# Experts' sums one tile ahead on ACT, the norm spread over 18 tiles; silu first in the mixer

## The chip, the cores and the metric

The kernel runs on one core of a Trainium2 chip. It has five engines with a queue each: TensorE (PE; PEld is its weight load), VectorE (DVE), ScalarE (ACT), GpSimd (POOL) and SyncE (SP), which here only issues transfers. Each works through its instructions in order and waits on semaphores for the others. The metric is the time of one execution in microseconds; the kernel before took 4078.71 us in the median of three runs (4073.13 to 4078.71).

## The reference, cut to what matters

The input is x, 8 images of 128 channels and 96 x 96 positions. One layer has two halves:

```python
# 1: token mixer on the channel-normed x, along rows and columns, forward and backward
uv = s @ W_in.T + b_in; u, v = split(uv)
u = silu(u); v = silu(conv1d_depthwise(v, 7 taps) + dw_b)
y = layernorm(u * v) * gamma + beta
x = x + 0.25 * (sum over the four directions of y @ W_out.T + b_out)
# 2: experts on every token (position) t = layernorm(x over channels)
p = softmax(t @ router_w + router_b)        # 8 experts
top_p, top_i = top_k(p, 2); top_p /= sum(top_p)
out = x + sum_k top_p[k] * (t @ expert_w[top_i[k]] + expert_b[top_i[k]])
```

## The kernel before, in words

There are three stages, one after the other: the first norm with the projection to u and v (the first 600 us of the trace), the mixer (to about 2280 us) and the experts (to the end).

**Mixer** (`mixer`). The work is cut into 32 half passes: 8 images, rows and columns, two halves of 48 lines. A half pass has 12 slots of 4 lines (`HCH`). In slot s VectorE scales the backward part of the lines of slot s-2 (`lines_out`, L1093), takes statistics of the lines of s (L1079, L1084), POOL adds the two directions (L917) and raises the variances to -1/2 (`power`, L908), and copies one chunk of v to its layout (`v_out`, L901; two chunks in slots 10 and 11). ACT scales the forward part of s-1, four instructions (`scale`, L1018), copies z out of PSUM (`z_out`, L1024) and applies silu to a chunk of u (L1004). In slots 4 to 11 each engine also does two of the 16 groups of the convolution for the next half pass: TensorE (`conv`, L960), ACT's silu out of PSUM (`conv_out`, L1010), VectorE's product with u (`product`, L1072). `conv` of a group waits for the silu two groups before it. TensorE's `turn` (L969) transposes z. The order on each engine is written out in `half_of`.

**Experts** (`experts`). A block is half an image: 4608 tokens, 36 tiles of 128 (`BT`), or 12 chunks of 384 (`KC`); there are 16 blocks. `block_of` writes out one block as 36 slots. In slot s:
- TensorE multiplies tile s with the eight experts' weights, two PSUM pairs of three matmuls of 512 columns each (`expert`, L1366): `pair[0]` holds experts 0 to 3, `pair[1]` experts 4 to 7, both double.
- VectorE multiplies the four results of `pair[0]` with their gates and adds them into `acc` (`gated`, L1658 and three times L1661); ACT does the products of `pair[1]` into `part` (L1467); POOL adds the four parts in two steps (L1529, L1531) and then `acc` into `fin` (L1535).
- After three tiles TensorE turns `fin` (`turn`, L1374) and VectorE adds the residual (`result`, L1669), which SP stores.

Beside this the engines prepare the next block in the same slots (`norm_steps`). Chunk n is at slot n: POOL adds z of rows and columns (`z_sum`, L1511, four slots earlier), ACT rounds it to 16 bits (`z_high`, L1422) and VectorE takes the rest (`z_low`, L1563, two slots earlier), TensorE projects it (`project`, L1313), VectorE adds it to x (`residual`, L1570), TensorE centres it (L1319), ACT copies and squares it (L1427, L1428), TensorE sums the squares (`var`, L1326). In slots 14 to 18 one 1/sqrt of the variances is computed for all tokens (L1580 to L1602, VectorE and ACT). In slots 19 to 31 each chunk is scaled (`spread`, `normal`, L1607), split in two 16 bit parts (`high` L1441 on ACT, `low` L1516 on POOL) and sent through the router (L1355) into `bank[2]`. In slots 31 to 35 VectorE computes the gates from the logits there (`gates_top` to `gates_out`, L1623 to L1651), with one exponential on ACT (L1445). ACT waits for them once, at its first tile of a block.

Before block 0 the slots run without experts (the loops below each `block_of`); POOL's `constants` (L1494 to L1500) come after its twelve `z_sum`.

## Time and profile before

| | |
|---|---|
| runs, median (lowest, highest) | 4078.71 us (4073.13, 4078.71) |
| profiled execution | 4073.54 us, its span 4071.7 us |
| busy PE, PEld | 3061.0 us (75%), 2016.1 us (50%) |
| busy DVE, ACT, POOL | 3283.0 us (81%), 2591.4 us (64%), 2998.3 us (74%) |
| granted TensorE clock, mean | 0.758 of full speed; 0.50 in the mixer |

How to read it: the times of the rows come from one profiled execution. An engine's share of the whole span is a mean over stages with different limits; what decides in a stage is seen in its timeline, where `[0.33 <-ACT sv]` means that the engine stood idle for 0.33 us until that instruction released it. A row with x4 is four instructions, their time from the first start to the last end. Start times of neighbours on one engine can overlap their ends by some 0.1 us, so that the time an instruction takes from its queue is the distance of two starts.

### The profile page before, as it was taken

To read this page: it belongs to the slowest core of one execution; us is meant where nothing else is said; L and a number is where in the kernel's file an instruction comes from. 1 tells how busy PE (TensorE), PEld (TensorE's weight loads), DVE (VectorE), ACT (ScalarE), POOL (GpSimd) and SP (SyncE) were. 2 spreads that over 40 slices of the span, in tenths; PEclk is the share of its full clock that TensorE was granted. 3 is DMA by queue.
4 is the path that set the end of the run, shared out by engine and by line. 5 is a ranking of instruction groups with operands and counts; after the bars stand their busy time and mean duration, and the time that the engine had idled before them with its cause. 6 is when DMAs were issued, how large, how long until landed. Compare 5 with 4: busy or idle time off the path is not lost. (4 is left out here: it accounts for less than half of the span.)

```text
span 4071.7 us, 79074 instructions
## 1 busy us (share of the span) xinstructions
PE 3061.0 (75%) x21582; PEld 2016.1 (50%) x21582; DVE 3283.0 (81%) x7151; ACT 2591.4 (64%) x6555; POOL 2998.3 (74%) x3494
## 2 busy tenths in 40 slices
PE   6699974777777777777777487877777777887777
PEld 3466654666666666666666243333333333433333
DVE  4477764888888888888889588888888888888888
ACT  2366655777777777777777466656555556666665
POOL 1243344888888888888888787778787777777778
PEclk8899996555555555555555689999899999999999
DMA  3477666555555555555553421323122121323110
GB/s 148 121 228 234 200 187 157 147 149 146 149 147 148 147 150 147 149 146 148 147 150 100 170 102 61 117 67 117 60 97 82 63 102 64 117 69 115 61 40 34
DMA packets 710342, 507.44 MB, mean 125 GB/s; under 512 B 374869, under 2 KB 671925, under 8 KB 704694
## 3 DMA queue, kind: packets, MB, share of 16 engines
q1 hardware_dynamic: 709814, 501.50, 41.0%
q8 instruction: 197, 3.23, 0.3%
q14 instruction: 331, 2.71, 0.2%
HBM read 312.17 MB, written 188.77 MB: 123 GB/s over the span
## 5 line engine op out<-in xcount | busy, mean ns | idle before, releaser
L1467 ACT ACTIVATE part<-pair,gate 128x128 f32<-128x128 f32 x2304 | 656.9, 370 | 624.7 <-PE pair L1366 501.4
L960 PE MATMUL pair<-t_w,v_t 55*96 55x96 f32 x8192 | 851.6, 389 | 164.1 <-ACT sv L1010 130.4
L960 PEld LDWEIGHTS pair<-t_w,v_t 55*96 55x96 f32 x8192 | 754.6, 268 | 256.8 <-ACT sv L1010 160.2
L908 POOL TENSOR_TENSOR rstd<-var,mhalf 96x8 f32<-96x8 f32 x384 | 765.4, 1993 | 39.6 <-DVE var L1084 23.8
L1018 ACT ACTIVATE y_t<-y_t,rstd 96x128 f32<-96x128 f32 x1536 | 505.2, 405 | 358.5 <-POOL rstd L908 358.4
L1661 DVE SCALAR_TENSOR_TENSOR acc<-pair,gate,acc 128x128 f32<-128x128 f32 x1728 | 606.2, 351 | 61.6
L1072 DVE TENSOR_TENSOR y_t<-sv,y_t 96x768 f32<-96x768 f32 x512 | 486.9, 968 | 179.8 <-ACT sv L1010 166.7
L969 PE MATMUL bank<-ident,y_t 96*128 96x96 f32 x1536 | 351.0, 382 | 333.2 <-POOL y_t L917 316.1
L1529 POOL TENSOR_TENSOR part<-part 128x256 f32<-128x256 f32 x576 | 431.7, 749 | 193.4 <-ACT part L1467 190.1
L917 POOL TENSOR_TENSOR y_t<-y_t 96x512 f32<-96x512 f32 x384 | 398.3, 1037 | 189.5 <-ACT y_t L1018 99.7
L1366 PE MATMUL pair<-ew_hi,tok_hi 128*128 128x512 f16 x1152 | 458.9, 398 | 104.7 <-DVE acc L1661 103.8
L1079 DVE BATCH_NORM_STATS2 stats<-y_t 96x6 f32<-96x256 f32 x1536 | 534.5, 406 | 0.0
L1366 PE MATMUL pair<-ew_hi,tok_lo 128*128 128x512 f16 x1152 | 458.5, 398 | 0.0
L1366 PE MATMUL pair<-ew_lo,tok_hi 128*128 128x512 f16 x1152 | 457.9, 398 | 0.0
L969 PEld LDWEIGHTS bank<-ident,y_t 96*128 96x128 f32 x1536 | 238.4, 217 | 413.9 <-POOL y_t L917 292.7
L1010 ACT ACTIVATE sv<-pair 96x768 f32<-96x768 f32 x512 | 407.7, 796 | 51.6 <-PE pair L960 51.6
L318 POOL TENSOR_TENSOR h_lo<-hf_n,h_hi 127x384 f16<-127x384 f32 x192 | 181.1, 943 | 347.0 <-ACT h_hi L480 346.6
L1093 DVE TENSOR_TENSOR y_t<-y_t,rstd 96x512 f32<-96x512 f32 x384 | 347.2, 904 | 33.2 <-POOL rstd L908 19.5
L1535 POOL TENSOR_TENSOR fin<-part,acc 128x128 f32<-128x128 f32 x576 | 272.6, 473 | 125.8 <-DVE acc L1661 63.9
L1658 DVE TENSOR_SCALAR acc<-pair,gate 128x128 f32<-128x128 f32 x576 | 199.0, 346 | 173.6 <-PE pair L1366 143.8
L1531 POOL TENSOR_TENSOR part<-part 128x128 f32<-128x128 f32 x576 | 292.2, 507 | 45.2
L901 POOL COPY v_t<-v_s 119x512 f32<-119x512 f32 x384 | 259.9, 686 | 31.6 <-DMA v_s<-v_tokens 31.6
(232 smaller groups left out, 6311.0 us busy)
## 6 DMA issues: line engine op xcount, KB each, us to landing
v_s<-v_tokens SPq DMA_DIRECT2D x768, 96.0 KB
u_s<-u_tokens SPq DMA_DIRECT2D x384, 192.0 KB, 2.6
xc<-in_x SPq DMA_DIRECT2D x32, 1152.0 KB, 6.5
v_tokens<-o_v SPq DMA_DIRECT2D x192, 192.0 KB, 2.5
u_tokens<-o_u SPq DMA_DIRECT2D x192, 192.0 KB, 2.6
z_cols<-zt SPq DMA_DIRECT2D x192, 192.0 KB, 2.7
z_rows<-zt SPq DMA_DIRECT2D x192, 192.0 KB, 2.7
zc<-z_cols SPq DMA_DIRECT2D x8, 4608.0 KB, 13.6
```

Of the source, the lines that this page charges most:

```text
L908: nc.gpsimd.tensor_tensor(rstd[0:LINE, n % 3, :, :], var[0:LINE, n % 3, :, :], mhalf[0:LINE, 0:1].unsqueeze(2).to_broadcast([LINE, CH, 2]) ...
L917: nc.gpsimd.tensor_tensor(y[:, :, :, 0], y[:, :, :, 0], y[:, :, :, 1], ALU.add).then_inc(s_z, 1)
L960: mm = nc.tensor.matmul(out[:, :, c, :], v_t[VR * r:VR * r + VK, k % 2, o, :, c], t_w[VR * r:VR * r + VK, o * CB + c, :].rearrange("p (m d ...
L969: mm = nc.tensor.transpose(bank[n % 4][:, j * LINE:(j + 1) * LINE], y_t[0:LINE, k % 2 * HL + n * CH + j, :, 0], ident[0:LINE, 0:LINE])
L1010: nc.scalar.activation(sv[0:LINE, o % 2, :, :, :].rearrange("p m r k -> p r m k"), pair[o % 2][0:LINE, :, 0:CB * 2 * HL].rearrange("p r (m ...
L1018: ins = nc.scalar.activation(y, y, ACT.Copy, scale=rstd[0:LINE, n % 3, j, 0:1])
L1072: nc.vector.tensor_tensor(y, sv[0:LINE, o % 2, :, :, :].rearrange("p m r (c d) -> p m (r c) d", d=2), u, ALU.mult).then_inc(s_y, 1)
L1079: ins = nc.vector.bn_stats(stats[0:LINE, n % 2, j, :], y_t[0:LINE, k % 2 * HL + n * CH + j, :, :].rearrange("p c d -> p (c d)"))
L1366: mm = nc.tensor.matmul(o, a[:, p, ts], b[:, es, :].rearrange("p e c -> p (e c)"), start=(k == 0), stop=(k == 2))
L1467: last = nc.scalar.activation(part[:, s % PR, e, :], pair[1][:, s % 2, e * C:(e + 1) * C], ACT.Copy, scale=gate[:, p, s, 4 + e:5 + e])
L1529: nc.gpsimd.tensor_tensor(p[:, 0:2, :], p[:, 0:2, :], p[:, 2:4, :], ALU.add).then_inc(s_pl, 1)
L1661: last = nc.vector.scalar_tensor_tensor(out=a, in0=pair[0][:, t % 2, e * C:(e + 1) * C], scalar=gate[:, p, t, e:e + 1], in1=a, op0=ALU.mul ...
```

## The change

In the mixer, ACT does the silu of the first group of a slot before the slot's scalings and the second after them, where both stood behind them. In the experts:
- a tile's work on experts 4 to 7 (TensorE, ACT, POOL's two sums) is done one slot ahead of its work on experts 0 to 3, and tile 0's in the last slot of the block before;
- VectorE starts its sum from POOL's (`in1=part`) and writes `fin`; `acc` and POOL's third sum are gone;
- the twelve chunks of the norm stand at slots -7, -6, -4, -3, -1, 1, 2, 4, 6, 7, 9, 11 (`norm_slot`), those below 0 being slots 29 to 35 of the block before, in place of 0 to 11;
- `z_low` moves from VectorE to POOL;
- ACT copies the logits out of PSUM, the gates are computed from the copy and begin one slot earlier (`GATE0`); the `var` of the block after waits for the copy and no longer for the gates.

```diff
-                        elif not first:
-                            scale(at.then(-1), k - 1, HCH - 1)
+                        if s < FIRST:
+                            if s >= 1:
+                                scale(at, k, s - 1)
+                            elif not first:
+                                scale(at.then(-1), k - 1, HCH - 1)
                         for o in groups_of(s):
                             if ahead >= 1:
                                 conv_out(at.then(1), o)
                             if o % 2 == 0:
+                                scale(at, k, s - 1)
                                 z_out(at, s - ZOUT)
```

```diff
+        FIRST_SLOT = LN_FIRST + ZS
...
-        GATE0 = BT - 5
+        GATE0 = BT - 6
+
+        def norm_slot(n):
+            return LN_FIRST + n * (KC - 1 - LN_FIRST) // (KC - 1)
+
+        def chunks(s, stage):
+            return [n for n in range(KC) if norm_slot(n) + stage == s]
...
                 for b in range(NBL):
+                    if b + 2 < NBL:
+                        next_zr(b + 2, 0)
+                        next_zr(b + 2, 1)
                     if b > 0:
                         store(b - 1, KC - 2)
-                    if b + 2 < NBL:
-                        next_zr(b + 2, 0)
-                    if b > 0:
                         store(b - 1, KC - 1)
                         if b + 1 < NBL:
                             load_x(b + 1, XG - 1)
                     if b + 2 < NBL:
-                        next_zr(b + 2, 1)
+                        next_zr(b + 2, 2)
                     store(b, 0)
                     if b + 2 < NBL:
-                        next_zr(b + 2, 2)
...
                 def var(at, n):
                     if n == 0:
-                        after(pe, s_gate, at(1))
+                        after(pe, s_lc, at(1))
...
-                def expert(at, p, t):
+                def expert(at, p, t, half, free, done):
+                    after(pe, free, at(BT, t - 1))
                     ts = slice(t * 128, (t + 1) * 128)
...
+                    es = slice(half * 4, half * 4 + 4)
+                    for k, (a, b) in enumerate(((tok_hi, ew_hi), (tok_hi, ew_lo), (tok_lo, ew_hi))):
+                        mm = nc.tensor.matmul(pair[half][:, t % 2, :], a[:, p, ts], b[:, es, :].rearrange("p e c -> p (e c)"),
+                                              start=(k == 0), stop=(k == 2))
+                    mm.then_inc(done, 1)
```

```diff
+                    for n in chunks(s, PJ):
+                        project(at, n)
+                    for n in chunks(s, CE):
+                        centre(at, p, n)
+                    for n in chunks(s, VA):
+                        var(at, n)
...
-                        expert(at, p, s)
+                        if s < BT - 1:
+                            expert(at, p, s + 1, 1, s_part, s_eb)
+                        elif ahead >= 1:
+                            expert(at.then(1), (k + 1) % 2, 0, 1, s_part, s_eb)
+                        expert(at, p, s, 0, s_fin, s_ea)
...
+                        if ahead >= 2:
+                            norm_steps(at.then(2), k % 2, s - BT)
+
+                for s in range(FIRST_SLOT, BT):
                     norm_steps(At(0, 0), 0, s)
+                    norm_steps(At(0, 1), 1, s - BT)
+                expert(At(0, 0), 0, 0, 1, s_part, s_eb)
...
+                def logits_out(at):
+                    act.wait_ge(s_lg, at(KC, KC))
+                    after(act, s_gate, at(1))
+                    nc.scalar.activation(logits[:, :, :].rearrange("p t e -> p (t e)"), bank[2][:, 0:BT * E], ACT.Copy
+                                         ).then_inc(s_lc, 1)
+
...
+                    if s == GATE0:
+                        logits_out(at)
                     if s == GATE0 + 2:
...
+                def gated(at, p, t):
+                    if t == 0:
+                        act.wait_ge(s_gate, at(1, 1))
+                    act.wait_ge(s_eb, at(BT, t + 1))
+                    after(act, s_fin, at(BT, t + 1 - PR))
...
+                        if s < BT - 1:
+                            gated(at, p, s + 1)
+                        elif ahead >= 1:
+                            gated(at.then(1), (k + 1) % 2, 0)
```

```diff
+                def z_low(at, n):
+                    pool.wait_ge(s_zh, at(KC, n + 1))
+                    nc.gpsimd.tensor_tensor(z_lo[:, n % ZR, :], zr[:, n, :], z_hi[:, n % ZR, :], ALU.subtract
+                                            ).then_inc(s_zl, 1)
...
+                def norm_steps(at, h, p, s):
+                    for n in chunks(s, ZS):
+                        z_sum(at, h, n)
+                    for n in chunks(s, ZH):
+                        z_low(at, n)
                     for n in range(KC):
                         if spread_slot(n) + 1 == s:
                             low(at, p, n)
 
+                def part_sum(at, t):
+                    pool.wait_ge(s_part, at(BT, t + 1))
+                    p = part[:, t % PR, :, :]
+                    nc.gpsimd.tensor_tensor(p[:, 0:2, :], p[:, 0:2, :], p[:, 2:4, :], ALU.add).then_inc(s_pl, 1)
+                    pool.wait_ge(s_pl, at(BT, t + 1))
+                    nc.gpsimd.tensor_tensor(p[:, 0, :], p[:, 0, :], p[:, 1, :], ALU.add).then_inc(s_sum, 1)
+
...
+                        if s < BT - 1:
+                            part_sum(at, s + 1)
+                        elif ahead >= 1:
+                            part_sum(at.then(1), 0)
...
+                            norm_steps(at.then(1), (k + 1) % BPI, (k + 1) % 2, s)
+                        if ahead >= 2:
+                            norm_steps(at.then(2), k % BPI, k % 2, s - BT)
+
+                for s in range(FIRST_SLOT, BT):
+                    norm_steps(At(0, 0), 0, 0, s)
+                    if s == norm_slot(KC - 1) + ZS:
                         constants()
-                    norm_steps(At(0, 0), 0, s)
-                    if s - ZS >= BT:
-                        z_sum(At(0, 1), 1, s - ZS - BT)
+                    norm_steps(At(0, 1), 1, 1, s - BT)
+                part_sum(At(0, 0), 0)
```

```diff
+                    dve.wait_ge(s_sum, at(BT, t + 1))
+                    after(dve, s_tr, at(KC, t // TPC + 1 - FR // TPC))
+                    f = fin[:, t % FR, :]
+                    for e in range(4):
+                        if e > 0:
+                            dve.wait_ge(s_gs, at(3 * BT, 3 * t + e))
+                        last = nc.vector.scalar_tensor_tensor(out=f, in0=pair[0][:, t % 2, e * C:(e + 1) * C],
+                                                              scalar=gate[:, p, t, e:e + 1],
+                                                              in1=f if e > 0 else part[:, t % PR, 0, :],
                                                               op0=ALU.mult, op1=ALU.add)
-                        last.then_inc(s_gs if e < 3 else s_acc, 1)
+                        last.then_inc(s_gs if e < 3 else s_fin, 1)
...
 LEAD = 3
+LN_FIRST = -7
 LN_STEPS = 8
```

ACT's queue in the mixer, one slot with two groups, before; `sv` is the silu of a group, `y_t<-y_t,rstd` the scalings, `zt` the copy of z, `y_t<-u_s` the silu of u:

```order
L1004 ACTIVATE y_t<-u_s 96x512
L1015 REGISTER_ALU
L1018 ACTIVATE y_t<-y_t,rstd 96x128 x4
L1008 REGISTER_ALU
L1010 ACTIVATE sv<-pair 96x2x48x8
L1024 ACTIVATE zt<-bank 128x384
L1008 REGISTER_ALU
L1010 ACTIVATE sv<-pair 96x2x48x8
L1004 ACTIVATE y_t<-u_s 96x512
```

and now:

```order
L1004 ACTIVATE y_t<-u_s 96x512
L1008 REGISTER_ALU
L1010 ACTIVATE sv<-pair 96x2x48x8
L1015 REGISTER_ALU
L1018 ACTIVATE y_t<-y_t,rstd 96x128 x4
L1024 ACTIVATE zt<-bank 128x384
L1008 REGISTER_ALU
L1010 ACTIVATE sv<-pair 96x2x48x8
L1004 ACTIVATE y_t<-u_s 96x512
```

The first `sv` of the slot now stands ahead of the scalings, the second where it was.

POOL's queue at the entry of the experts, before (`tok_hi` and `tok_lo` here are the memsets of the constants):

```order
L1511 TENSOR_TENSOR zr<-zr,zc 128x384 x12
L1494 MEMSET rs 128x288
L1496 MEMSET order 128x1 x8
L1498 MEMSET tok_hi 32x9216
L1500 MEMSET tok_lo 32x9216
L1516 TENSOR_TENSOR tok_lo<-hf_b,tok_hi 127x384 x12
L1511 TENSOR_TENSOR zr<-zr,zc 128x384 x4
```

and now, from the last but one `z_lo` on:

```order
L1545 TENSOR_TENSOR z_lo<-zr,z_hi 128x384
L1540 TENSOR_TENSOR zr<-zr,zc 128x384
L1545 TENSOR_TENSOR z_lo<-zr,z_hi 128x384
L1523 MEMSET rs 128x288
L1525 MEMSET order 128x1 x8
L1527 MEMSET tok_hi 32x9216
L1529 MEMSET tok_lo 32x9216
L1545 TENSOR_TENSOR z_lo<-zr,z_hi 128x384
L1550 TENSOR_TENSOR tok_lo<-hf_b,tok_hi 127x384 x8
```

The `z_lo` of the last chunk now stands behind the memsets. Two sums of the next block's z come between the last four `tok_lo`, and one `z_lo` (outside the piece shown).

POOL's queue in slots 26 and 27 of a block, before:

```order
L1529 TENSOR_TENSOR part<-part 128x256
L1531 TENSOR_TENSOR part<-part 128x128
L1535 TENSOR_TENSOR fin<-part,acc 128x128
L1516 TENSOR_TENSOR tok_lo<-hf_b,tok_hi 127x384 x2
L1529 TENSOR_TENSOR part<-part 128x256
L1531 TENSOR_TENSOR part<-part 128x128
L1535 TENSOR_TENSOR fin<-part,acc 128x128
L1516 TENSOR_TENSOR tok_lo<-hf_b,tok_hi 127x384
```

and now, in the same slots:

```order
L1565 TENSOR_TENSOR part<-part 128x256
L1567 TENSOR_TENSOR part<-part 128x128
L1550 TENSOR_TENSOR tok_lo<-hf_b,tok_hi 127x384 x2
L1540 TENSOR_TENSOR zr<-zr,zc 128x384
L1565 TENSOR_TENSOR part<-part 128x256
L1567 TENSOR_TENSOR part<-part 128x128
L1550 TENSOR_TENSOR tok_lo<-hf_b,tok_hi 127x384
L1545 TENSOR_TENSOR z_lo<-zr,z_hi 128x384
```

A tile has two sums in place of three; sums of z and `z_lo` of the block after the next stand among the `tok_lo` of the next.

## Rows read from the trace of the kernel before

**Rows 1.** Windows view: us, busy time by engine (count), clock, DMA share, GB/s

```profile
1400.00:1600.00 200.00, 145.43 (x1212) 123.77 (x1212) 178.65 (x352) 151.13 (x348) 172.40 (x143) 0.50 0.54 147
2700.00:2900.00 200.00, 158.83 (x872) 77.89 (x871) 167.44 (x410) 122.04 (x365) 158.73 (x246) 0.94 0.26 90
```

**Rows 2.** Timeline, VectorE in a mixer half: start, us, instruction [idle <-releaser]

```profile
1502.44 0.68 DVE L1093 TENSOR_TENSOR y_t<-y_t,rstd 96x512 f32<-96x512 f32 x1
...
1504.83 1.81 DVE L1072 TENSOR_TENSOR y_t<-sv,y_t 96x768 f32<-96x768 f32 x2
...
1509.37 2.02 DVE L1072 TENSOR_TENSOR y_t<-sv,y_t 96x768 f32<-96x768 f32 x2 [0.33 <-ACT sv L1010]
...
1529.14 0.68 DVE L1093 TENSOR_TENSOR y_t<-y_t,rstd 96x512 f32<-96x512 f32 x1
...
1552.98 2.02 DVE L1072 TENSOR_TENSOR y_t<-sv,y_t 96x768 f32<-96x768 f32 x2 [2.62 <-ACT sv L1010]
```

**Rows 3.** Timeline, ACT's scalings in the same stretch of the mixer

```profile
1507.31 1.33 ACT L1018 ACTIVATE y_t<-y_t,rstd 96x128 f32<-96x128 f32 x4 [1.14 <-POOL rstd L908]
...
1550.95 1.31 ACT L1018 ACTIVATE y_t<-y_t,rstd 96x128 f32<-96x128 f32 x4 [1.39 <-POOL rstd L908]
```

**Rows 4.** L1651, the last gate operation: ns, first and last start

```profile
L1651 DVE TENSOR_TENSOR gate<-gate,m x16: 457/458/460, 2358.6 to 4002.9; 128x288 f32<-128x288 f32 x16
```

**Rows 5.** Groups by line: engine, operation, count, busy us, mean ns, idle before

```profile
L1467 ACT ACTIVATE part<-pair,gate 128x128 f32<-128x128 f32 x2304 | 656.9, 370 | 624.7 <-PE pair L1366 501.4 <-DVE gate L1651 112.1 <-POOL fin L1535 7.8
L1661 DVE SCALAR_TENSOR_TENSOR acc<-pair,gate,acc 128x128 f32<-128x128 f32 x1728 | 606.2, 351 | 61.6
...
L1535 POOL TENSOR_TENSOR fin<-part,acc 128x128 f32<-128x128 f32 x576 | 272.6, 473 | 125.8 <-DVE acc L1661 63.9 <-issue 14.6 <-POOL part L1531 12.4
...
L1511 POOL TENSOR_TENSOR zr<-zr,zc 128x384 f32<-128x384 f32 x192 | 241.1, 1259 | 19.5 <-DMA zr<-z_rows 19.5
...
L1516 POOL TENSOR_TENSOR tok_lo<-hf_b,tok_hi 127x384 f16<-127x384 f32 x192 | 173.0, 914 | 9.4 <-ACT tok_hi L1441 9.4
...
L1570 DVE SCALAR_TENSOR_TENSOR x<-bank,scales,x 128x384 f32<-128x384 f32 x192 | 117.4, 611 | 16.4 <-PE bank L1313 15.9
```

**Rows 6.** Timeline, TensorE in tiles 2 to 5 of an experts block

```profile
3021.55 0.63 PE L1366 MATMUL pair<-ew_lo,tok_hi 128*128 128x512 f16 x1
...
3028.39 0.38 PE L1366 MATMUL pair<-ew_hi,tok_hi 128*128 128x512 f16 x1
...
3029.68 0.33 PE L1313 MATMUL bank<-z_hi,wout_hi 128*128 128x384 f16 x1
...
3031.46 0.38 PE L1366 MATMUL pair<-ew_hi,tok_hi 128*128 128x512 f16 x1
```

**Rows 7.** Timeline, VectorE in that block: gates, rstd's end, next gates

```profile
3015.35 0.46 DVE L1651 TENSOR_TENSOR gate<-gate,m 128x288 f32<-128x288 f32 x1
...
3072.73 0.49 DVE L1602 CAST vparts_b<-rest 32x384 bf16<-32x384 f32 x1
...
3106.23 0.45 DVE L1623 TENSOR_REDUCE m<-bank 128x36 f32<-128x288 f32 x1
```

**Rows 8.** Timeline, POOL, first sums of two tiles without norm work between

```profile
3105.36 0.73 POOL L1529 TENSOR_TENSOR part<-part 128x256 f32<-128x256 f32 x1
...
3107.12 0.73 POOL L1529 TENSOR_TENSOR part<-part 128x256 f32<-128x256 f32 x1
```

**Rows 9.** Timeline, POOL's power in the mixer

```profile
1504.99 2.29 POOL L908 TENSOR_TENSOR rstd<-var,mhalf 96x8 f32<-96x8 f32 x1
...
1509.12 1.64 POOL L908 TENSOR_TENSOR rstd<-var,mhalf 96x8 f32<-96x8 f32 x1
```

**Rows 10.** Instructions of L1563, z_lo on VectorE: ns min/median/max

```profile
L1563 DVE TENSOR_TENSOR z_lo<-zr,z_hi x192: 544/809/1530, 2298.7 to 3928.8; 128x384 f16<-128x384 f32 x192
```

**Rows 11.** Timeline, entry of the experts: first memset, the last project

```profile
2313.51 7.77 POOL L1498 MEMSET tok_hi<- 32x9216 f16 x1
...
2323.93 0.33 PE L1313 MATMUL bank<-z_hi,wout_hi 128*128 128x384 f16 x1
```

109 lines of the change are left out of this document (27 added, 82 removed).

## The prediction

> **What bounds the kernel now.** I read the windows view first, then the waits, then one half of the mixer and one block of the experts, instruction by instruction. The windows say that no engine is full: in the mixer VectorE is 89% busy with TensorE at half clock throughout, in the experts VectorE is 84%, TensorE and POOL 79%, at a clock of 0.94 [rows 1]. So the time lies in stretches, each with a limit of its own.
>
> Mixer (32 halves of 12 slots each; 52.5 us from 1502.44 to the end of the pair at 1552.98 in the half shown [rows 2], which crosses the end of the loop, and by my estimate some 2.5 less in the others; slots 4 to 11 also carry two conv groups of the next half). In slots 5 to 11 VectorE is the limit: `lines_out` of slot 5 starts at 1502.44 and that of slot 11 at 1529.14, 4.45 us a slot, and in every second slot its two products (1.81 us where nothing holds them) start 0.33 us late and take 2.02 us, since each waits for ACT's silu [rows 2]. ACT's silu is late because it stands behind the four scalings, and these wait 1.14 us for POOL's power [rows 3]. At slot 4 the same queue costs more: products wait 2.62 us [rows 2], since the first silu stands behind a scaling that starts only at 1550.95 [rows 3].
>
> Experts (16 blocks of 36 tiles). The gates of successive blocks are (4002.9 - 2358.6)/15 = 109.6 us apart [rows 4], and ACT waits 112.1 us in all for them [rows 5]. Within a block I see four stretches. (a) Tiles 0 to 11, TensorE's: 3.07 us from one tile to the next, of which 1.29 for the experts and 1.78 for a chunk of the next block's norm, no gap between [rows 6]. (b) Tiles 12 to 18, VectorE's, with the rstd chain; a and b end 57.4 us after the gates (3015.81 to 3073.22) [rows 7]. (c) Tiles 19 to 30, POOL's: one tile's three sums take 1.76 us [rows 8] and a chunk's tok_lo 0.91 [rows 5]; 33.0 us to the first gate operation [rows 7]. (d) The gate chain, VectorE's: the remaining 109.6 - 90.4 = 19.2 us.
>
> **The change part by part.**
> Mixer. The silu of the even group moves ahead of the scaling, nothing is added. In slots 6, 8 and 10 the late start (0.33) and the gap within the pair (2.02 - 1.81 = 0.21) go: 3 x 0.54 = 1.6 us. Slot 11 has a smaller one, 0.4. In slot 4 the first product starts 2 us earlier, but the second silu still stands behind the scaling (1550.95 + 1.3, then z's copy 0.4 and the silu 0.8, ends 1553.4), so the pair ends at 1554.35 instead of 1555.0: 0.65 us. Together 2.65 us a half on VectorE. What is late next is POOL: its power takes 2.29 us where `lines_out` follows the products without a gap and 1.64 where a gap lets it through [rows 9], and in slots 10 and 11 it lays out two chunks of v instead of one. I take 0.5 us back for that: 2.1 us x 31 halves that carry conv groups = 65 us. Bounds: only slot 4's 0.65 x 31 = 20, and all of it, 82.
>
> Experts, a block in the steady state.
> (a) The 12 chunks now begin in the last seven tiles of the block before (29, 30, 32, 33, 35), so tiles 0 to 11 hold 7 instead of 12: TensorE loses 5 x 1.78 = 8.9 us and needs some 29 for the stretch. POOL is next: a tile now costs it 1.76 less the third sum (0.47 with its hand-over about 0.53) = 1.23, and tiles 0 to 7 hold five z sums of 1.26 and five z_lo, which no row shows on POOL; tok_lo, the same shape and operation there, takes 0.91 [rows 5]. That is 9.8 + 6.3 + 4.6 = 20.7 us against TensorE's 19.2. I give 1.5 us back: 7.4 saved.
> (b) Four fused multiply-adds (0.35 us each [rows 5]) in place of a multiply of the same size and three: nothing. VectorE's added wait for POOL's part sum is hidden as ACT and POOL work one tile ahead. What queues behind it is the whole gate chain; if the cover goes it costs at most ACT's 1.1 (four copies of 0.37 less their overlap [rows 5]) + POOL's 1.2 us a tile.
> (c) POOL per tile 0.53 less, over 10 tiles 5.3; but three z sums and two z_lo (3.8 + 1.8) come into this stretch: even. The gate chain starts one tile earlier, minus 2.6, with a result and the logits' copy before it, plus 1.1: 1.5 saved.
> (d) Three residual adds (0.61 each, [rows 5]) come into the chain and two z_lo (0.81 median [rows 10]) leave it; three gate operations now read the logits from where ACT put them, as z_lo reads its inputs, and z_lo's own times spread by 1.0 us beside POOL [rows 10]: a third of that each, 1.0 in all (bounds 0 and 3). +1.2. The jump to the next block's tile 0: gates, ACT 1.1, POOL 1.2 = 2.5 us with hand-overs against 2.1 of work on tile 35: +0.4.
> Sum: -7.4 - 1.5 + 1.2 + 0.4 = -7.3 us, x 15 = -110. z_lo leaves VectorE (12 a block, 0.54 to 1.53 us each [rows 10]), which I price at nothing beyond (d), as VectorE is not the limit in (a). Bounds: -3 a block if POOL keeps the five z sums and z_lo of (a) exposed; -12 if every stretch runs at its limit.
>
> Entry of the experts. The order of POOL puts the last chunk's z_lo behind the two memsets (7.77 us each [rows 11]), where z_lo used to be on VectorE. The last project ran at 2323.9, with the memsets from 2313.5 beside it [rows 11]. Now POOL has 12 z sums and 11 z_lo before the memsets, 12 x 1.26 + 11 x 0.91 = 25.1 us instead of 15.1, so they start 10 us later, near 2323.5, and end 15.5 us after that, at 2339; with the z_lo of 0.9 behind them the last project starts near 2340, 16 us late. I take 15, as the sums may run closer together. Two z sums and a z_lo come ahead of the last tok_lo: 3.4. Three residuals and the logits' copy: 2. Together +20; bounds 14 and 25.
> Tail: the last block has no norm; 36 tiles at POOL's 1.76 become VectorE's 1.67 (four at 0.35 with hand-overs, 1.49, and a third of a result of 0.55): -3, and the first tile's hand-over +1: -2.
>
> Sum: 65 + 110 + 2 - 20 = 157 us less. The profiled execution took 4073.5 us (span 4071.7 and 1.8 around it), 0.13% below the runs' median of 4078.7, inside their spread. 4073.5 - 157 = 3916.5, so **3916 us**.
>
> **Two rules weighed.** z_lo on VectorE takes 0.54 us at its fastest and up to 1.53 [rows 10], so something beside it holds it. The Trainium skill (SBUF — State Buffer, "Who interferes with whom") says that a VectorE operation with two SBUF inputs and a GpSimd one that reads SBUF exclude each other, and one with at most one SBUF input does not. By that rule the spread of z_lo is POOL's doing (the rows agree), and it speaks against one edit: three gate operations that read PSUM now read two SBUF inputs. If each met a z sum from its start, they would lose 3 x 1.26 = 3.8 us a block where the sum has 1.0, and the time would be 3916 + 2.8 x 15 = 3958, which lies in the range. TensorE's 512-column matmul takes 0.63 us at the clock's low level after a stall and 0.38 at the high one [rows 6]. The Trainium skill (TensorE: Matmul & The Clock Gate, "The HAM clock gate") says that the clock follows how busy the engine has been; it speaks against thinning out stretch (a), and is the last rival.
>
> **The rivals.**
> 1. POOL takes over in the experts. For it: 79% busy now, it gains z_lo and loses one sum, and two engines exclude each other on such operations. Against: by count it loses 36 x 0.53 = 19 us a block and gains 12 x 0.91 = 11. Then -3 a block: 4073.5 - 65 + 20 - 45 - 2 = 3982.
> 2. POOL takes over in the mixer: gain 20 instead of 65, so 3962. For it: power grows by 0.65 us each time it loses its gap [rows 9]. Against: at 2.29 the power leaves 1.8 us of a slot of 4.1 for the line sum and the copy of v.
> 3. More gain: each stretch at its limit and all 2.65 us in the mixer, 4073.5 - 82 - 180 + 14 - 3 = 3822; halfway 3869.
> 4. Slower: the low clock in stretch (a). TensorE had no gap there and now has some. If all of it ran at the low level, its 29 us would be 58: +29 x 15 = 435, 4351 us; half of it, 4134. It decides against the change from 157/435 = 36% of that stretch. Against: it must still be busy over 80% there, and the experts as a whole run at 0.94 with 79% busy [rows 1].
> 5. The change does not do what it says: the chunks moved into the gate chain hold TensorE in order behind VectorE, the experts' matmuls queue behind them, and (a) only moves to (d). Then the blocks gain nothing and the mixer remains: 4073.5 - 65 + 20 = 4028.
>
> **How the numbers follow.** Forecast (3885 to 3945) 0.50; rival 1 0.14; rival 2 0.12; rival 3 0.16; rival 4 0.03; rival 5 0.05. Range 3845 to 3990 leaves out rivals 4 and 5 and the far half of 3. About 0.2% (8 us) is what a measurement can tell from no change. Faster: all but rival 4, and some of what I don't see: 0.95; same 0.02; slower 0.03.
>
> **What would show it.** Mixer: halves 2.1 us shorter, the products' wait for the silu gone, power at 2.3 everywhere. Experts: gates 102.3 us apart; ACT's wait for the gates down to some us a block but still there; TensorE's stretch of 3.07 us tiles replaced by 2.4 us ones; first gates near 2358.6 - 65 + 20 = 2314. The forecast is wrong if the blocks stay above 106, if the mixer's halves get less than 1 us shorter, or if 0.63 us matmuls appear in tiles 0 to 11.

## The result and the profile after

The changed kernel takes 4053.0 us in the median of five runs (4039.3 to 4053.9), against 4075.6 before on the same chip: ratio 0.9936, 95% interval 0.9918 to 0.9954. That is 0.64% faster. I had forecast 3916 with a range from 3845 to 3990: the sign was right, the gain was 23 us where I had 157.

Four distances between starts in the two profiled executions (spans 4071.7 and 4051.2 us) say where:

| | before | after | change | forecast |
|---|---|---|---|---|
| start of the trace to the mixer's last `lines_out` | 2274.7 | 2237.7 | -37.0 | -65 |
| from there to the first gates | 83.9 | 114.5 | +30.6 | +20 |
| first gates to the sixteenth | 1644.3 | 1634.0 | -10.3 | -110 |
| from there to the end | 68.8 | 65.0 | -3.8 | -2 |

The row of the gates that answers to [rows 4], in the view of one line's instructions (ns, then first and last start):

```profile
L1682 DVE TENSOR_TENSOR gate<-gate,m x16: 457/458/459, 2352.2 to 3986.2; 128x288 f32<-128x288 f32 x16
```

In the first row the first stage is 2.1 us longer in this execution, so the mixer itself gave 39. Of the 10.3 us of the blocks, 8.1 are the last period, in which no norm runs (106.1 to 98.0); the first got 3.3 longer (105.3 to 108.6). A block in the middle went from 110.3 to 109.8. So the experts' part bought nothing where I expected most.

The windows that answer to [rows 1], us and busy time by PE, PEld, DVE, ACT and POOL, clock, DMA share, GB/s:

```profile
1400.00:1600.00 200.00, 145.79 (x1242) 125.30 (x1242) 183.44 (x359) 155.48 (x360) 189.93 (x147) 0.50 0.55 152
2700.00:2900.00 200.00, 157.89 (x842) 77.00 (x841) 150.78 (x386) 119.33 (x355) 140.34 (x196) 0.91 0.25 86
```

In the mixer POOL is the fullest engine now (190 of 200 us, 172 before). In the experts VectorE lost 17 us of work and POOL 18, TensorE is as busy as it was, and yet no time came off: engines with less to do and the same period are waiting for each other. The page's costliest groups (busy us, mean ns, idle before and its releaser) show who for whom:

```profile
L1492 ACT ACTIVATE part<-pair,gate 128x128 f32<-128x128 f32 x2304 | 656.8, 372 | 410.8 <-PE pair L1374 379.3
...
L1565 POOL TENSOR_TENSOR part<-part 128x256 f32<-128x256 f32 x576 | 424.6, 737 | 450.6 <-ACT part L1492 448.1
...
L1693 DVE SCALAR_TENSOR_TENSOR fin<-pair,gate,part 128x128 f32<-128x128 f32 x576 | 199.1, 346 | 328.4 <-PE pair L1374 221.6
```

ACT's 112 us of waiting for the gates [rows 5] are 12 (six times), as meant. But VectorE stands 328 us before the first sum of a tile, and its releaser is TensorE.

To place this, I took the starts of VectorE's first sum of each tile, in the mean of twelve blocks from the third on:

| us, tiles | 0 to 12 | 12 to 19 | 19 to 24 | 24 to 29 | 29 to 36 | block |
|---|---|---|---|---|---|---|
| before | 38.8 | 18.5 | 11.4 | 14.7 | 26.9 | 110.3 |
| after | 30.6 | 20.2 | 12.3 | 15.3 | 31.5 | 109.8 |

The first stretch gave the 8 us that it should; every later stretch gave some back.

**Gate chain.** VectorE's timeline in slots 30 and 31 of one block, after (start, us, instruction):

```profile
2991.06 0.44 DVE L1654 TENSOR_REDUCE m<-logits 128x36 f32<-128x288 f32 x1
2991.54 1.03 DVE L1655 TENSOR_TENSOR dl<-logits,m 128x288 f32<-128x288 f32 x1
2992.49 0.97 DVE L1656 TENSOR_TENSOR oh<-logits,m 128x288 f32<-128x288 f32 x1
2993.50 0.59 DVE L1657 TENSOR_TENSOR oh<-oh,order 128x288 f32<-128x288 f32 x1
2994.21 0.62 DVE L1601 SCALAR_TENSOR_TENSOR x<-bank,scales,x 128x384 f32<-128x384 f32 x1
```

and TensorE's beside it:

```profile
2991.28 0.63 PE L1374 MATMUL pair<-ew_hi,tok_lo 128*128 128x512 f16 x1
2994.88 0.91 PE L1329 MATMUL bank<-x,centre_w 128*128 128x384 f32 x2 [2.97 <-DVE x L1601]
2995.63 1.44 PE L1336 MATMUL bank<-sq_b,var_sel 128*96 128x384 f32 x2
2996.87 0.63 PE L1374 MATMUL pair<-ew_hi,tok_hi 128*128 128x512 f16 x1
...
3007.89 0.91 PE L1329 MATMUL bank<-x,centre_w 128*128 128x384 f32 x2 [2.10 <-DVE x L1601]
```

The residual add (L1601) of a moved chunk stands behind four gate operations. TensorE's `centre` waits 2.97 us for it, and the experts' matmuls stand behind `centre`; three slots later the same costs 2.10.

**Mixer.** VectorE in slots 10 to 0 of a half, after, which answers to [rows 2]:

```profile
1456.38 0.68 DVE L1095 TENSOR_TENSOR y_t<-y_t,rstd 96x512 f32<-96x512 f32 x1
...
1458.76 2.23 DVE L1074 TENSOR_TENSOR y_t<-sv,y_t 96x768 f32<-96x768 f32 x2
1460.91 0.68 DVE L1095 TENSOR_TENSOR y_t<-y_t,rstd 96x512 f32<-96x512 f32 x1
...
1464.94 1.27 DVE L1074 TENSOR_TENSOR y_t<-sv,y_t 96x768 f32<-96x768 f32 x1 [0.56 <-ACT sv L1010]
1466.14 0.68 DVE L1095 TENSOR_TENSOR y_t<-y_t,rstd 96x512 f32<-96x512 f32 x1
...
1468.67 0.68 DVE L1095 TENSOR_TENSOR y_t<-y_t,rstd 96x512 f32<-96x512 f32 x1
```

From one `lines_out` to the next: 4.53 (slot 10), 5.23 (slot 11), 2.53 (slot 0). POOL's timeline in slot 10, before:

```profile
1475.33 1.04 POOL L917 TENSOR_TENSOR y_t<-y_t 96x512 f32<-96x512 f32 x1
1476.31 1.16 POOL L901 COPY v_t<-v_s 119x512 f32<-119x512 f32 x2
1477.44 2.35 POOL L908 TENSOR_TENSOR rstd<-var,mhalf 96x8 f32<-96x8 f32 x1
```

and after:

```profile
1457.23 1.04 POOL L917 TENSOR_TENSOR y_t<-y_t 96x512 f32<-96x512 f32 x1
1458.21 1.97 POOL L901 COPY v_t<-v_s 119x512 f32<-119x512 f32 x2
1460.14 2.35 POOL L908 TENSOR_TENSOR rstd<-var,mhalf 96x8 f32<-96x8 f32 x1
```

The two copies of v used to run in the gap that the late silu left before VectorE's products (1.16 us). Now the products (1458.76) start in the middle of them: the copies take 1.97 us, and the products 2.23 where a pair that nothing holds takes 1.81. In slot 11 the delay reaches ACT as well, since its scalings wait for the power that POOL does behind the copies, and the second silu stands behind the scalings:

```profile
1462.52 1.32 ACT L1018 ACTIVATE y_t<-y_t,rstd 96x128 f32<-96x128 f32 x4 [1.76 <-POOL rstd L908]
```

That is where VectorE's wait of 0.56 us for `sv` in slot 11 comes from.

**Entry.** The changed kernel, POOL and TensorE:

```profile
2278.24 0.91 POOL L1545 TENSOR_TENSOR z_lo<-zr,z_hi 128x384 f16<-128x384 f32 x1 [3.98 <-ACT z_hi L1438]
...
2299.72 7.77 POOL L1529 MEMSET tok_lo<- 32x9216 f16 x1
2307.57 0.91 POOL L1545 TENSOR_TENSOR z_lo<-zr,z_hi 128x384 f16<-128x384 f32 x1
...
2308.63 0.48 PE L1323 MATMUL bank<-z_hi,wout_hi 128*128 128x384 f16 x1 [13.05 <-POOL z_lo L1545]
```

The last project waits 13.05 us for the `z_lo` behind the memsets, as forecast. Not forecast: POOL's z_lo waits for ACT's z_hi (3.98 us at one, 7.8 in all). ACT's queue shows why: the z_hi stands behind the centred copy and the square of an earlier chunk, and the copy waits for TensorE:

```profile
2276.70 0.58 ACT L1443 ACTIVATE xc_b<-bank,proj_c 128x384 f32<-128x384 f32 x1 [1.06 <-PE bank L1329]
2277.18 0.57 ACT L1444 ACTIVATE sq_b<-bank,proj_c 128x384 f32<-128x384 f32 x1
2277.64 0.93 ACT L1438 ACTIVATE z_hi<-zr 128x384 f16<-128x384 f32 x2
```

### The profile page after: what moved, and what is told of

It is laid out like the page before. It is cut to its first block and busy times, and to the rows that moved or that the text cites. A ratio compares the mean times of both kernels' runs of the same rounds, so it can differ in the third digit from the quotient of the medians.

```text
span 4051.2 us, 77074 instructions
## 1 busy us (share of the span) xinstructions
PE 3086.0 (76%) x21582; PEld 2024.2 (50%) x21582; DVE 3149.3 (78%) x6959; ACT 2604.1 (64%) x6571; POOL 2958.0 (73%) x3110
## 5 line engine op out<-in xcount | busy, mean ns | idle before, releaser
L960 PE MATMUL pair<-t_w,v_t 55*96 55x96 f32 x8192 | 812.6, 385 | 66.7 <-POOL v_t L901 34.2
L908 POOL TENSOR_TENSOR rstd<-var,mhalf 96x8 f32<-96x8 f32 x384 | 806.9, 2101 | 33.5 <-DVE var L1086 15.2
L1693 DVE SCALAR_TENSOR_TENSOR fin<-pair,gate,fin 128x128 f32<-128x128 f32 x1728 | 606.3, 351 | 61.7
L1374 PE MATMUL pair<-ew_hi,tok_hi 128*128 128x512 f16 x1152 | 474.5, 412 | 11.8 <-DVE fin L1693 8.1
L1374 PE MATMUL pair<-ew_lo,tok_hi 128*128 128x512 f16 x1152 | 473.1, 411 | 0.0
L1374 PE MATMUL pair<-ew_hi,tok_lo 128*128 128x512 f16 x1152 | 470.4, 408 | 0.0
L1693 DVE SCALAR_TENSOR_TENSOR fin<-pair,gate,part 128x128 f32<-128x128 f32 x576 | 199.1, 346 | 328.4 <-PE pair L1374 221.6
L1010 ACT ACTIVATE sv<-pair 96x768 f32<-96x768 f32 x512 | 406.6, 794 | 18.5 <-PE pair L960 10.2
L901 POOL COPY v_t<-v_s 119x512 f32<-119x512 f32 x384 | 307.4, 809 | 30.5 <-DMA v_s<-v_tokens 30.5
L1567 POOL TENSOR_TENSOR part<-part 128x128 f32<-128x128 f32 x576 | 265.4, 461 | 45.2
L1004 ACT ACTIVATE y_t<-u_s 96x512 f32<-96x512 f32 x384 | 255.0, 666 | 23.5 <-DMA u_s<-u_tokens 23.4
```

Source lines behind the costliest of these rows:

```text
L908: nc.gpsimd.tensor_tensor(rstd[0:LINE, n % 3, :, :], var[0:LINE, n % 3, :, :], mhalf[0:LINE, 0:1].unsqueeze(2).to_broadcast([LINE, CH, 2]) ...
L960: mm = nc.tensor.matmul(out[:, :, c, :], v_t[VR * r:VR * r + VK, k % 2, o, :, c], t_w[VR * r:VR * r + VK, o * CB + c, :].rearrange("p (m d ...
L1010: nc.scalar.activation(sv[0:LINE, o % 2, :, :, :].rearrange("p m r k -> p r m k"), pair[o % 2][0:LINE, :, 0:CB * 2 * HL].rearrange("p r (m ...
L1374: mm = nc.tensor.matmul(pair[half][:, t % 2, :], a[:, p, ts], b[:, es, :].rearrange("p e c -> p (e c)"), start=(k == 0), stop=(k == 2))
L1693: last = nc.vector.scalar_tensor_tensor(out=f, in0=pair[0][:, t % 2, e * C:(e + 1) * C], scalar=gate[:, p, t, e:e + 1], in1=f if e > 0 els ...
```

## The experiments

Theory: the mixer's gain is real and alone; in the experts, chunks in the gate chain hold TensorE behind VectorE (rival 5), and the entry pays for the memsets. Rivals: POOL, or the lead of half a tile, lengthens the blocks. Times are medians of four executions (two for the last kernel, five for the changed one); the kernel before took 4071 to 4076 us beside them. The table gives the same stretches; "entry" is from the mixer's last `lines_out` to the first gates' end.

| kernel | time | 0-12 | 12-19 | 19-24 | 24-29 | 29-36 | block | entry |
|---|---|---|---|---|---|---|---|---|
| before | 4075 | 38.8 | 18.5 | 11.4 | 14.7 | 26.9 | 110.3 | 84.3 |
| changed | 4053.0 | 30.6 | 20.2 | 12.3 | 15.3 | 31.5 | 109.8 | 115.0 |
| mixer only | 4034.9 | 38.8 | 18.5 | 11.5 | 14.8 | 26.8 | 110.3 | 84.3 |
| R: residual first | 4010.2 | 30.7 | 19.8 | 12.4 | 15.1 | 29.1 | 107.1 | 116.1 |
| C: constants first | 4027.9 | 30.6 | 20.4 | 12.2 | 15.3 | 31.1 | 109.6 | 102.4 |
| chunks at 0 to 11 | 4015.7 | 39.2 | 20.7 | 12.3 | 11.9 | 24.0 | 108.0 | 104.3 |
| R+C | 3996.3 | 30.7 | 19.6 | 12.6 | 14.9 | 29.1 | 106.9 | 102.7 |
| R+C, own half first | 4038.5 | 30.9 | 20.6 | 13.0 | 15.3 | 29.3 | 109.2 | 102.4 |
| R+C, three copies of v in slot 4 | 4006.4 | 30.8 | 19.4 | 12.4 | 14.7 | 29.2 | 106.4 | 103.2 |
| M: R+C, chunks from -3 | 3984.5 | 34.5 | 20.2 | 12.4 | 11.9 | 27.2 | 106.2 | 95.3 |
| M, z_lo on VectorE | 4008.8 | 34.8 | 20.0 | 12.3 | 12.0 | 28.7 | 107.8 | 95.3 |
| M, no lead of half a tile | 4366.9 | 42.3 | 24.6 | 18.0 | 15.9 | 28.8 | 129.7 | 96.7 |
| M, slack in the chain | 3997.7 | 35.9 | 19.5 | 11.8 | 11.9 | 28.3 | 107.4 | 93.8 |
| V: M, copies of v moved | 3953.2 | 34.3 | 20.1 | 12.5 | 11.9 | 27.2 | 106.0 | 95.6 |
| V, square first on ACT | 3955.5 | 34.2 | 19.7 | 12.4 | 12.0 | 27.6 | 105.9 | 95.6 |
| V, `acc` back | 4003.8 | 36.1 | 19.7 | 12.4 | 13.0 | 27.7 | 109.0 | 95.6 |
| V, `acc`, own half first | 3983.0 | 35.8 | 18.4 | 11.6 | 14.0 | 28.1 | 107.8 | 95.3 |

**1. The mixer's part alone.** The change's first diff on the kernel before.

> The kernel before with the mixer's part of the change alone. In the changed kernel the start of the last line scaling on VectorE came at 2237.7 us in place of 2274.7, with the first stage ending 2 us later, so its halves are 1.0 us shorter (49.9 to 48.9) or 1.8 (52.4 to 50.6, where the loop ends), where I had forecast 2.1. Theory M: the mixer is a stage of its own and its gain is this, whatever the experts do: time 4075 - 38 = 4037, with the slots unchanged against the changed kernel (slots 5 to 9 at 4.13 us, slot 11 at 5.23). Then the experts' part alone is worth +16 us, a loss. Rival: something of the mixer's gain or the experts' loss comes from the two together (the start of the experts, transfers): then this kernel gains clearly less than 38 us, and takes 4050 to 4065.

4034.9 us (ratio 0.9900, interval 0.9884 to 0.9917): 40.6 us, the blocks and the entry to 0.1 us as before. The mixer is a stage by itself, and by difference the experts' part of the change was a loss of 18 us (4053.0 against 4034.9).

**2. Residual ahead of the gate operations (R).** On VectorE:

```diff
+                        if ahead >= 2:
+                            norm_steps(at.then(2), k % 2, s - BT)
                         if ahead >= 1:
                             norm_steps(at.then(1), (k + 1) % 2, s)
-                        if ahead >= 2:
-                            norm_steps(at.then(2), k % 2, s - BT)
```

> The changed kernel, with one edit: on VectorE, in slots 29 to 35, the residual add of the chunk moved there stands ahead of the slot's gate operations, where it stood behind them. In the changed kernel tiles 29 to 33 take 18.5 us in place of 12.4 before. Theory A: TensorE waits there in order, at `centre`, for the residual add that stands behind three or four gate operations (3.1 us at one tile, 2.1 at another), and the experts' matmuls queue behind it. Then the stretch goes back to some 14 us, the blocks from 109.8 to about 106, and the time to 4053 - 4 x 14 = 3997, between 3985 and 4015. Rival B: POOL is what holds the chunks there (its z_lo came 0.5 to 1.6 us late for the project), or the low clock (matmuls of 0.63 us in that stretch) that any gap brings: then the stretch stays above 17 us and the time above 4035.

4010.2 us: 43 off, within the time that theory A gave. But tiles 29 to 33 stayed above 17 us (18.5 to 17.6), as rival B had it, and not near 14; more came off tiles 33 to 36 (13.0 to 11.4). So the place of the residual add is 2.8 us a block of the loss, and something else holds these tiles too. POOL in slot 29 of this kernel:

```profile
3074.31 0.91 POOL L1550 TENSOR_TENSOR tok_lo<-hf_b,tok_hi 127x384 f16<-127x384 f32 x1
3075.18 1.20 POOL L1540 TENSOR_TENSOR zr<-zr,zc 128x384 f32<-128x384 f32 x1
3076.33 0.92 POOL L1545 TENSOR_TENSOR z_lo<-zr,z_hi 128x384 f16<-128x384 f32 x1
3077.20 0.73 POOL L1565 TENSOR_TENSOR part<-part 128x256 f32<-128x256 f32 x1
```

and VectorE, which waits for that sum:

```profile
3074.45 0.35 DVE L1693 SCALAR_TENSOR_TENSOR fin<-pair,gate,part 128x128 f32<-128x128 f32 x1 [1.45 <-POOL part L1567]
...
3078.56 0.35 DVE L1693 SCALAR_TENSOR_TENSOR fin<-pair,gate,part 128x128 f32<-128x128 f32 x1 [2.08 <-POOL part L1567]
```

A `tok_lo`, a sum of z and a `z_lo` (3.0 us) between two tiles' sums is more than the slot holds. The low clock alone does not explain the stretch: here the share of its 512-column matmuls that took over 0.6 us falls from 29 to 15%, but in experiment 4, without chunks in the gate chain, it is 24% and the stretch is at its shortest.

**3. Constants first (C).** `constants()` ahead of POOL's loop, in its 19.7 us wait for the first z.

> The changed kernel, with POOL's constants (memsets, 16.3 us) ahead of its first sum of z, in the 19.7 us in which POOL waits for the first z to land. Theory: the last project, which ran at 2308.6, runs some 16 us earlier, since the last z_lo stood behind the memsets and nothing else did; the first gates come 15 to 16 us earlier, and the blocks are as they were: 4053 - 16 = 4037, between 4033 and 4041. Rival: the entry is bound by the chain of ACT's z_hi, POOL's z_lo and TensorE, which POOL waited for four times (7.8 us in all), and the transfers that now run beside memsets: then less than 8 us comes off, 4045 or more.

4027.9 us: 25 off in the medians, 9 more than the theory gave. The two profiled executions differ by 18.4, of which the entry is 12.6 (115.0 to 102.4), the blocks 1.5 and the time up to the mixer's last `lines_out` 4.3, which the edit does not touch. The twelfth project starts 59.5 us after that `lines_out`, 71.0 in the changed kernel, 49.2 before: the memsets were 12 of 22, and 10 are something else.

**4. The chunks back at 0 to 11.** `LN_FIRST = 0`.

> The changed kernel with the twelve chunks of the norm back at slots 0 to 11, as before; everything else (the half tile ahead, z_lo on POOL, POOL's two sums, the logits' copy, the gate chain one slot earlier) stays. Theory A (the chunks moved into the gate chain give back there what they take from tiles 0 to 11): tiles 0 to 12 go from 30.6 us to some 38, tiles 29 to 33 from 18.5 to 13, and the blocks take 110 to 112 us; with the entry some 5 us shorter, since no part of the block after's norm stands in it, the time is 4045 to 4085. Rival C (the long gate chain comes from the half tile ahead or from the logits' copy, not from the chunks): tiles 29 to 33 stay above 17 us while tiles 0 to 12 lose their 8, the blocks take 117 or more and the time is above 4140.

4015.7 us, 37 *faster* than the changed kernel and 30 below theory A's range: its mechanism, with more given back than it said (blocks of 108.0 for 110 to 112, an entry 10.7 shorter for 5). Spreading the chunks took 8.6 us from tiles 0 to 12 and gave 3.4 back in 24 to 29 and 7.5 in 29 to 36: as it stood, it was a loss of 1.8 us a block. Here one chunk goes in each slot, and the first ten projects at the entry start 2.3 us apart (26.6 to 47.2 us after the last `lines_out`), in the changed kernel 2.9 (25.6 to 51.8). With twelve chunks over 18 slots the lead of `LEAD` = 3 slots is at times a lead of two chunks, and ACT's z_hi stands behind the centred copy of the chunk ahead, which waits for TensorE (the rows under Entry). That is how I read most of the other 10 us; no run isolates it.

**5. Both edits (R+C).**

> The changed kernel with both edits: the residual add ahead of the gate operations, and POOL's constants ahead of its sums. The first alone took 43 us off the changed kernel (4053 to 4010), the second 25 (4053 to 4028), of which 12.6 in the trace lie in the entry. If the two are independent (one is in the blocks, the other in the entry), the time is 4010 - 13 to 25, so 3985 to 3997. If less than 8 us comes off 4010, the entry waits for something that the first edit has made late (the residual adds ahead of the first gates). This kernel is also what the other three of this call are compared with.

3996.3 us, 14 below R: they add up (the four executions lie between 3987 and 4011).

**6. A tile's own half first on TensorE.** The two `expert` calls of a slot exchanged.

> Both edits, and on TensorE the matmuls of experts 0 to 3 of tile s ahead of those of experts 4 to 7 of tile s+1, where they stood behind them. With the chunks back at slots 0 to 11 tiles 12 to 24 still took 33.0 us in place of 29.8 before. Theory H: wherever TensorE is held by the norm's chain (the turns of the rstd, the spreads) VectorE waits 0.64 us more for its half, since the next tile's other half stands ahead of it; with the order turned tiles 12 to 24 lose 1 to 3 us a block, and the time falls by 15 to 45 us against the kernel with both edits. Rival: ACT's and POOL's half then comes late in its turn (a hand-over of ACT 1.1, POOL 1.2 us a tile), and VectorE waits for POOL's sum instead: no gain, or a loss of up to 30 us, with POOL as the releaser of VectorE's first sum of a tile.

4038.5 us, 42 slower: the rival, by more than its 30. VectorE's first sum of a tile now waits most for POOL (the row of the profile's page):

```profile
L1692 DVE SCALAR_TENSOR_TENSOR fin<-pair,gate,part 128x128 f32<-128x128 f32 x576 | 199.9, 347 | 301.8 <-POOL part L1567 126.9
```

**7. Chunks from slot -3 on (M).** `LN_FIRST = -3`.

> Both edits, with the twelve chunks at slots -3, -2, -1, 0, 2, 3, 4, 5, 7, 8, 9, 11: three in place of five of them within the gate chain of the block before, and none of their sums of z ahead of slot 29. Moving five chunks took 8.5 us from tiles 0 to 12 (39.2 to 30.7) and gave 3.2 us back at tiles 24 to 29, where POOL's sums of z and z_lo stand among its tok_lo (11.9 to 15.1), and 5.1 at tiles 29 to 36 (24.0 to 29.1). Theory P (each chunk in tiles 0 to 12 costs TensorE 1.7 us, and one within the gate chain 1.0 us of VectorE; ahead of slot 29 POOL is the limit): tiles 0 to 12 take 34.0, 24 to 29 take 12, 29 to 36 take 27, the blocks 105.8 in place of 107.1, and the time is 15 to 25 us below the kernel with both edits. Rival: the chunks at three slots in a row (33 to 35) hold TensorE as they did before, or tiles 24 to 29 are long for another reason: no gain or a loss.

3984.5 us. The stretches came as theory P priced them (34.5, 11.9, 27.2), the block at 106.2 for 105.8, the time 12 lower for 15 to 25.

**8. Three copies of v in slot 4.**

```diff
-            return range(0) if s < 2 else range(s - 2, s - 1) if s < HCH - 2 else range(2 * s - HCH, 2 * s - HCH + 2)
+            return range(0) if s < 2 else range(s - 2, s - 1) if s < 4 else range(2, 5) if s == 4 else range(s, s + 1)
```

> Both edits, and in the mixer three chunks of v laid out in slot 4 and one in each of slots 5 to 11, in place of one in slots 4 to 9 and two in slots 10 and 11. In the changed kernel slot 10 takes 4.53 us, slot 11 5.23 and the next 2.53, where 4.12, 4.12 and 2.2 would do; the two copies take 1.97 us there in place of 1.17 before, and run beside VectorE's products. Theory V: POOL is the limit in slots 10 and 11 (line sum 1.04, copies 1.97, power 2.35), so slots 10 and 11 go to some 4.13 and the next to 2.2 (1.8 us), slot 4 gets 0.5 longer as POOL has 0.7 us free there and two more copies of 0.6: 1.3 us a half, 40 us below the kernel with both edits. Rival: slot 4's longer power delays ACT's scalings, the second silu and with it the convolution of the next groups, and slot 4 grows by 1 us or more; or the copies meet the products in every slot: 0 to 10 us.

4006.4 us, no gain over 3996.3: the rival. Slots 10, 11 and 0 lost 1.7 us (from 4.53, 5.65, 2.47 to 4.12, 4.68, 2.13, means over the halves), but slots 4 and 5 took it all (6.93 to 7.14, 4.12 to 5.60).

**9. z_lo back on VectorE.**

> The kernel with both edits and the chunks from slot -3 on (3984.5 us), with z_lo back on VectorE, behind the residual add of its slot. My prediction priced the move of z_lo to POOL at nothing for VectorE and at 0.91 us each for POOL. Theory Z1: the move helps in the blocks, since each z_lo in the gate chain (five of the twelve now stand in slots 31 to 35) costs VectorE 0.6 to 0.8 us there, where VectorE is the limit, 3 to 4 us a block, and hurts only at the entry, where POOL does the sums of z and z_lo in turn (31.2 us in place of 16.0): 15 x 3.5 = 52 more in the blocks and some 8 to 10 less in the entry, so 4020 to 4035. Rival Z2: POOL is the engine that matters (it holds the operations of VectorE with two inputs back, and hands its sums to VectorE), so the blocks get no longer or shorter, and the time falls by the entry's 8 to 10 us or more: 3975 or less.

4008.8 us, 24 slower: theory Z1 for the blocks (1.6 us longer, of it 1.5 in tiles 29 to 36), half its size. The entry stays at 95.3, where both theories had 8 to 10 less: it does not matter there who makes z_lo.

**10. Two copies of v in slot 4, two in slot 11 (V).**

```diff
+            return range(0) if s < 2 else range(s - 2, s - 1) if s < 4 else range(2, 4) if s == 4 else range(s - 1, s) if s < 11 else range(10, 12)
```

> The same kernel (3984.5 us), and in the mixer two chunks of v in slot 4 and one in each slot from 5 to 10, two in slot 11. With three in slot 4 and one in slots 5 to 11 the slots 10, 11 and the next lost 1.8 us, but slots 4 and 5 took 1.7 more, so that nothing was gained. Theory V2: slot 4 had 0.7 us of POOL free and takes one more copy of 0.6 at no cost, a second one not; then slot 10 goes from 4.53 to 4.12, slot 11 stays near 5.2, slots 4 and 5 as in the changed kernel: 0.4 to 0.5 us a half, 12 to 15 us. Rival: POOL's work in slots 4 to 11 (line sums, copies and powers) is the limit of the mixer as a whole now, and a copy costs its time wherever it stands: no gain, within 4 us.

3953.2 us (ratio 0.9701, interval 0.9683 to 0.9718), 31 below M, twice what theory V2 gave. Slot 10 went to 4.12 as said, and slot 11 from 5.65 to 5.05, where I had no change: 1.0 us a half. As I read it, POOL no longer comes into slot 11 late. One copy fitted in slot 4 at no cost, the second of the run before did not. This is the best kernel of the study, 2.5% below the changed one.

**11. No lead of half a tile.** `expert(at, p, s, 1, ...)` ahead of `expert(at, p, s, 0, ...)`, ACT and POOL in the tile's own slot.

> The same kernel (3984.5 us), with the half of experts 4 to 7 in the tile's own slot on TensorE, ACT and POOL, ahead of the other half on TensorE, no longer one tile ahead. VectorE's first sum of a tile then waits for ACT (1.14 us) and POOL (1.2) behind TensorE's first half. Theory: where TensorE runs ahead (tiles 0 to 12) its two buffers hide that; wherever it was held, and all through the gate chain, VectorE waits some 1.8 us for POOL's sum, in some ten to twenty tiles a block: 15 x 18 to 36 us more, 4250 to 4500. Rival: TensorE's double pairs give VectorE the sums early enough nearly everywhere, and the lead of a tile was worth less than 3 us a block: below 4030.

4366.9 us: to the fused sum on VectorE the lead is worth 24 us a block; without it the first sum of a tile waits 647 us in all (272 in M).

**12. Slack in the rstd chain.** Its steps at slots 12, 13, 13, 15, 17, 19 in place of 14, 15, 15, 17, 18, 19; chunks at -3 to 7 and 9.

> The same kernel (3984.5 us), with the chunks at slots -3 to 7 and 9 (the last two slots earlier than now), the chain of the rstd starting in slot 12 and 13 in place of 14 and 15, with TensorE's turn of it in slot 15 (now 17), VectorE's split in slot 17 (now 18) and the spreads from slot 19 as now. So every step that TensorE has in the chain is asked for at least a slot after what it waits for was queued. Theory R: tiles 12 to 24 are 2.8 us longer than before (32.6 to 29.8) because TensorE is held in the chain, in order, with both halves of its tiles behind it, the half of the next tile ahead of the one VectorE waits for, at the low clock after it (16 to 20% of its matmuls there at 0.63 us, none before in tiles 12 to 19). Then tiles 12 to 24 lose 2 to 4 us, tiles 0 to 12 gain at most 0.5, and the time is 25 to 50 us lower. Rival: that stretch is bound by what VectorE and POOL do there, and it stays within 1 us; then tiles 0 to 12, with their twelve chunks' parts closer together, get longer by about what comes off behind them, and the time stays within 8 us.

3997.7 us. Tiles 12 to 24 lost 1.3 us, less than theory R gave, and tiles 0 to 12 and 29 to 36 took 2.5: slower by 13 us.

**13. `acc` and POOL's third sum back, the lead kept.**

> The best kernel so far (3953.2 us: both edits, the chunks from slot -3 on, the copies of v moved), with VectorE's sum as before the change: a multiply and three fused additions into `acc`, and POOL's third sum of `part` and `acc` into `fin`; the half of experts 4 to 7 stays one tile ahead. Theory F: tiles 12 to 24 (32.5 us against 29.8 before the change, in every kernel with the fused sum) are longer because VectorE, which waited for TensorE alone, now waits for ACT's and POOL's half as well; without it they go to some 30, and tiles 24 to 29, where POOL is the limit, from 11.9 to 14.5, and 29 to 36 rise by the third sums (0.5 us a tile beside a full VectorE, hidden or not): net within 0 to +3 us a block, 3950 to 4000. Rival G: the length of tiles 12 to 24 comes from TensorE's order alone (the half of the next tile ahead of the one VectorE wants, 0.64 us each time it was held): then they stay at 32 or more, and the blocks take 3 us or more longer, 3995 or above.

4003.8 us. Tiles 12 to 24 took 32.1 us (32.6 in V) and the blocks 3.0 more: rival G, and theory F falls. The fused sum is worth those 3.0 us a block, 1.8 of them in tiles 0 to 12 and 1.1 in tiles 24 to 29. VectorE at tiles 18 and 20 of a block, waiting for TensorE:

```profile
3009.10 0.35 DVE L1697 TENSOR_SCALAR acc<-pair,gate 128x128 f32<-128x128 f32 x1 [1.80 <-PE pair L1376]
...
3017.62 0.35 DVE L1697 TENSOR_SCALAR acc<-pair,gate 128x128 f32<-128x128 f32 x1 [1.01 <-PE pair L1376]
```

**14. The square ahead of the gates' wait on ACT**, in the last slot of a block.

> The same best kernel (3953.2 us), and on ACT, in the last slot of a block alone, the centred copy and the square of the chunk ahead of the next block's tile 0, which waits for the gates. Theory: TensorE's `var` waits for that square (ACT reached it at 3044.4 us in the trace, 1.1 us late, behind the four copies of tile 0) and tile 1's and tile 0's matmuls stand behind it in order, for which VectorE waits 2.6 us at tile 0. So about 1.1 us a block goes: 15 x 1.1 = 16, 3937. Rival: POOL's sum of tile 0 comes 1.1 us later in its turn and VectorE waits for that: no change, 3949 to 3957.

3955.5 us, no change: the rival's figure, and its reason too. The 2.6 us of the theory were read at a jump where the hardware loop over two blocks ends. VectorE waited as long there before the change: 2.5 to 2.7 us, and 2.4 to 3.1 in the changed kernel, at tile 0 of blocks 3, 5, 7, 9 and 11 (the first is 0). At the jumps inside the loop's body it waited 0 us before, and 0.7 to 1.2 in the changed kernel. There the wait rose with this edit from 0.1 us (0.7 at one) to between 0.8 and 1.8, and it ends when POOL's sum of the tile does, though the profile names no releaser ("issue"):

```profile
2731.05 0.46 POOL L1567 TENSOR_TENSOR part<-part 128x128 f32<-128x128 f32 x1
...
2731.60 0.35 DVE L1692 SCALAR_TENSOR_TENSOR fin<-pair,gate,part 128x128 f32<-128x128 f32 x1 [0.84 <-issue]
```

**15. `acc` back and the own half first.**

> The kernel with VectorE's sum independent of POOL (`acc` and POOL's third sum back, 4003.8 us), and on TensorE the tile's own half ahead of the next tile's other half. There tiles 12 to 24 took 32.1 us, with VectorE waiting 1.8 us for TensorE at tile 18 and 1.0 at tile 20, each behind a stop of TensorE in the rstd chain. Theory G: it is the next tile's half that stands ahead of VectorE's own behind each stop; now that VectorE waits for nothing else, tiles 12 to 24 take 30.5 us or less (29.8 before the change). Rival: TensorE's stops themselves are longer (later steps of the chain, the low clock after them): they stay above 31.5.

3983.0 us, 21 less. Tiles 12 to 24 took 30.0 us, 29.8 before the change: theory G. The same two tiles start without a wait:

```profile
3001.76 0.34 DVE L1697 TENSOR_SCALAR acc<-pair,gate 128x128 f32<-128x128 f32 x1
...
3009.74 0.34 DVE L1697 TENSOR_SCALAR acc<-pair,gate 128x128 f32<-128x128 f32 x1
```

Of TensorE's 512-column matmuls in tiles 12 to 19 none took over 0.6 us here or before the change, 10 to 24% in the kernels with the next tile's half first. So the order is shown to be the cause, but not how much of it is the half that stands ahead and how much the low clock that goes with it. And the order can be turned only together with `acc`: with the fused sum (experiment 6) tiles 12 to 24 took 33.6 us, as VectorE waited for POOL.

## Why the prediction was wrong, step by step

Most of the miss is in the blocks: -7.3 us each in the forecast, -0.5 in the middle. Stretch (a) came 0.8 better than forecast, and (b) 2.7, (c) 2.0 and (d) 3.0 worse.

- **Mixer, -65: measured -37 (-1.2 us a half).** The gains of slots 4, 6 and 8 came as priced, or more (0.68, 0.61, 0.61 for 0.65, 0.54, 0.54). The term that failed is "I take 0.5 us back for that", POOL with its two copies: it measured 1.7 (slot 10 short of its gain by 0.4, slot 11 0.6 longer where it should be 0.4 shorter, slot 0 0.3 longer). I had the place and the engine, but priced the copies by their time in the gap that the edit removed. Experiment 10 shows it by its cure. Rival 2 named the engine, and its gain of 20 us was too small.
- **(a), -7.4: measured -8.2.** Right. TensorE stayed the limit, busy 30.0 of 30.7 us in tiles 0 to 12 of a block (35.7 of 38.4 before).
- **(b), 0: measured +2.7 over tiles 12 to 24.** I looked at VectorE's instructions and at ACT's and POOL's lead, and not at what the lead puts in TensorE's queue: 0.64 us of matmuls for the next tile ahead of those VectorE waits for, behind each stop of TensorE in the rstd chain (experiment 15).
- **(c), -1.5: tiles 24 to 29 +0.5.** Without the moved chunks 2.8 us came off these five tiles (11.9 in experiment 4), of which the third sum is only 1.1 (13.0 with it, experiment 13) where I had 0.53 a tile, and the sums of z and z_lo that come in took 3.4, on a shorter stretch than I had spread them over. "Even" was the sum over (c), but the load falls on five slots.
- **(d), +1.2 and +0.4 for the jump: tiles 29 to 36 +4.6.** This is the largest of the steps that failed: "three residual adds (0.61 each)" counted what they take on VectorE and not where they stand. TensorE waits in order behind them; putting them ahead of the gate operations gave 2.8 us a block back (experiments 2 and 5). Rival 5 named this wait, and I gave it 5%; its outcome for the blocks came true, but its one cause is 2.8 us a block of a miss of 6.8.
- **Contention in the gate chain, +1.0: measured nothing in the sum.** See the last section.
- **Entry, +20: measured +30.6.** The routers' 3.4 came as said (from 12.5 us between the first spread and the last router to 15.8). The memsets' 15 measured 12; 10 more came in the row of projects, and the last router to the gates took 5.6 longer for my 2.
- **Tail, -2: measured -3.8.** The right sign, at nearly twice the size.
- **Rival 4.** No matmul of 0.63 us appears in tiles 0 to 12 (7% before). The low level came elsewhere: from 0 to 21% of these matmuls in tiles 12 to 19, from 12 to 29% in tiles 29 to 36.

The measured terms make 37 + 10 + 4 - 31 = 20 us, the difference of the two spans. What stays open: what the rest of (d) is once the residual adds stand ahead (tiles 29 to 36 take 29.1 us, 26.9 before; POOL's work between two sums is seen there, but not tested), what the low clock alone costs, and whether the uneven chunks are all of the entry's 10 us (argued from ACT's rows).

## What to carry to other kernels

When work moves into another stretch, follow each engine's queue there in order and ask who waits behind the moved instruction: what it costs is less its own time than the place where it stands. A gap on one engine may be the room in which another works at full speed; if an edit closes it, price that work by its time beside a neighbour. When half of a change gains and half loses, run each half alone first.

## What the runs showed of the hardware

The gate operation that subtracts the maximum took 458 ns from the PSUM bank in every block; from ACT's copy in SBUF it took 1.02 to 1.03 us in fourteen blocks, beside a `z_lo` that POOL had begun 0.2 us earlier, 0.46 in the last, where POOL has no norm work, and this in the first, where POOL does sums of z and z_lo without a gap beside it:

```profile
2338.44 3.89 DVE L1655 TENSOR_TENSOR dl<-logits,m 128x288 f32<-128x288 f32 x1
```

Yet the gate chain's own operations add up to 10.0 us, from 10.1 before. Groups by line (busy us, mean ns), after:

```profile
L1655 DVE TENSOR_TENSOR dl<-logits,m 128x288 f32<-128x288 f32 x16 | 18.7, 1171 | 0.5
...
L1669 DVE TENSOR_TENSOR l<-l,order 128x288 f32<-128x288 f32 x16 | 7.3, 458 | 0.5
```

and before:

```profile
L1624 DVE TENSOR_TENSOR dl<-bank,m 128x288 f32<-128x288 f32 x16 | 7.3, 458 | 0.6
...
L1638 DVE TENSOR_TENSOR l<-l,order 128x288 f32<-128x288 f32 x16 | 20.0, 1248 | 0.6
```

Which operation meets POOL changed, and not how much is lost. The Trainium skill (SBUF — State Buffer, "Who interferes with whom") says that a VectorE operation with two SBUF inputs and a GpSimd one that reads SBUF lock each other out. The trace agrees for L1655, L1656 and L1638: both inputs are in SBUF, and they are slow where POOL was already at work. The 3.8 us a block that I had worked out by it did not come: 0.7 and 0.4 us came at the two reads of the copy (L1655, L1656), and 0.8 and 0.6 went at two operations that POOL no longer met (L1669 and L1681, where L1638 and L1650 were 1.25 and 0.87). L1650, a TENSOR_SCALAR on one tile of 128x36, was slow beside a sum of z as well (0.96 us, 0.24 alone).

TensorE's clock: in the slots shown under Gate chain its 512-column matmuls took 0.63 us (the level of 1.2 GHz) both before and after it stood still for 2.97 us. The first of them at that level is

```profile
2989.15 0.63 PE L1374 MATMUL pair<-ew_hi,tok_hi 128*128 128x512 f16 x1
```

and ahead of it TensorE had stopped for 1.22 and 1.63 us. The granted clock was 1.00 of full speed from 2984 to 2988, 0.61 from 2988 to 2992 and again from 2996 to 3000, and 1.00 from 3000 to 3004. The Trainium skill (TensorE: Matmul & The Clock Gate, "The HAM clock gate") ties the clock to how busy the engine has been. Thinning out tiles 0 to 12 did not lower it: 1.00 in each of fourteen blocks, 0.89 to 0.96 before.
